# A state-space layer and its feed-forward stage on one core: the 16 tiles of the scan stage written out, with some steps of a tile and of a unit in other places

### Which function is being tuned?

```python
xn = layernorm(_layernorm(x), in_norm_alpha, in_norm_bias)
x_in, z = split(xn @ in_proj_w.T + in_proj_b)
x_conv = silu(depthwise_conv4(x_in) + conv_b)
Bm, Cm = split(x_conv @ x_proj_w.T + x_proj_b)
delta  = clip(softplus(x_conv @ dt_proj_w.T + dt_proj_b), 1e-4, 10)
for t in range(2048):                      # the scan
    dA = exp(clip(delta[t] * A, -10, 0))
    h  = dA * h + delta[t] * Bm[t] * x_conv[t]
    if t % 16 == 15:
        h = h * min(1, 10 / norm(h))       # norm over the 16 states
    y[t] = sum_n(Cm[t] * h) + D * x_conv[t]
out = (y * silu(z)) @ out_proj_w.T + out_proj_b
x = x + layernorm(residual + out, norm_alpha, norm_bias)
# second part: a gated feed-forward on _layernorm(x)
xk, xr = mixes of each step with the step before it
x = x + sigmoid(xr @ W_r) * (square(relu(xk @ W_k)) @ W_v)
```

### What does the change do?

The loop on the engines goes: all 20 rounds of `pipeline` are written out, so every semaphore value and address is a constant. In the scan stage's tile, ScalarE's copies of u (`split_u`) come ahead of the exponentials of slot 10, `conv_tap` ahead of `move_y` in chunk 5, `move_bc` goes from chunk 3 to chunk 4, the exponentials of slot 13 come ahead of the sigmoid of chunk 6, and one exponential of the 64 goes from slot 10 to slot 9 (the entry 29 of `PART` becomes 30). On TensorE the products for C stay in chunk 3, those for B go to chunk 4 ahead of `in_proj`, and the first half of `gather_y(2)` goes from chunk 4 to chunk 5. In the second stage ScalarE's `move_xf(j)` comes ahead of `norm1(j + 1)`. In the diff the functions of ScalarE's, then of TensorE's scan program, then of ScalarE's second stage are touched.

```diff
--- before.py
+++ after.py
@@ -54,7 +54,7 @@
     SLOTS = NCH * B
     KC = w["conv_w"].shape[2]
 
-    PART = (0, 3, 10, 16, 22, 27, 29, 32, 42, 48, 54, 60, 64)
+    PART = (0, 3, 10, 16, 22, 27, 30, 32, 42, 48, 54, 60, 64)
     PARTS = len(PART) - 1
     FIRST = SLOTS - PARTS
     GR = NCH // 2
@@ -153,12 +153,7 @@
 
         def pipeline(eng, body, last=None):
 
-            for i in range(-3, 3):
-                body(i, i % 2)
-            with eng.Fori(0, (NT - 6) // 2) as j:
-                body(2 * j + 3, 1)
-                body(2 * j + 4, 0)
-            for i in range(NT - 3, NT + 1):
+            for i in range(-3, NT + 1):
                 body(i, i % 2)
                 if i == NT - 1 and last is not None:
                     last()
@@ -516,6 +511,9 @@
                         squares(B * c)
                     if c == 0 and now:
                         exp_dt(0)
+                    if c == 5 and now:
+                        split_u(0)
+                        split_u(1)
                     new_decays(B * c)
                     if c == 2 and now:
                         exp_dt(1)
@@ -526,6 +524,8 @@
                         log_dt(0)
                     if c == 1 and soon:
                         norm2()
+                    if c == 5 and soon:
+                        conv_tap()
                     if final and 1 <= c <= EG:
                         move_y(c - 1)
                     elif old and not final and c in (1, 3, 5, 6):
@@ -536,24 +536,21 @@
                         move_xnt()
                     if c == 3 and now:
                         log_dt(1)
+                    if c == 4 and now:
                         move_bc()
                     if c == 4 and soon:
                         move_xin(0)
                         move_xin(1)
-                    if c == 5:
-                        if now:
-                            split_u(0)
-                            split_u(1)
-                        if soon:
-                            conv_tap()
                     if c == 6:
                         if inside(i, 3):
                             deviations(i + 3)
+                        new_decays(B * c + 1)
                         if soon:
                             sigmoid(0)
                             sigmoid(1)
                             sigmoid(2)
-                    new_decays(B * c + 1)
+                    else:
+                        new_decays(B * c + 1)
                     if c == 7 and inside(i, 3):
                         norm1(i + 3)
 
@@ -594,10 +591,12 @@
                                         xconv[:, k, :], start=(k == 0), stop=(k == EG - 1))
                     ins.then_inc(s_dt_ps, 1)
 
-                def bc_proj():
+                def c_proj():
                     pe.wait_ge(s_xnt, DT2 * (f1 + 1 if inside(i, 2) else NT))
                     for k in range(EG):
                         te.matmul(p_c[0:N, 0:B * T], w_bc[:, k, N:2 * N], xconv[:, k, :], start=(k == 0), stop=(k == EG - 1))
+
+                def b_proj():
                     for b in range(B):
                         for k in range(EG):
                             ins = te.matmul(p_c[:, B * T + b * N:B * T + (b + 1) * N], xconv[:, k, b * T:(b + 1) * T], w_bc[:, k, 0:N],
@@ -696,18 +695,18 @@
                         if old:
                             gather_y(1, 6, N)
                         if now:
-                            bc_proj()
+                            c_proj()
                     if c == 4:
+                        if now:
+                            b_proj()
                         if soon:
                             in_proj(0)
                             in_proj(1)
-                        if old:
-                            gather_y(2, 0, 8)
                     if c == 5:
                         if now:
                             turn_u()
                         if old:
-                            gather_y(2, 8, N)
+                            gather_y(2, 0, N)
                     if c == 6 and old:
                         gather_y(3, 0, N)
                     if c < NCH - 1 and inside(i, 0):
@@ -1166,10 +1165,9 @@
                     sqrt1(j + 1)
                 if has(j):
                     norm2(j)
+                    move_xf(j)
                 if has(j + 1):
                     norm1(j + 1)
-                if has(j):
-                    move_xf(j)
                 if has(j - 1):
                     sigmoid_r(j - 1)
                 if has(j + 3):
```

### What did one profiled run look like?

One profiled execution on the slowest core, in us unless ns is written; L12 is line 12 of the kernel. 1 busy time (PEld: TensorE's weight loads), 2 busy tenths in 40 slices (PEclk: granted clock), 3 DMA queues, 4 the chain that ended last, 5 costly groups with the idle time before them and its releaser, 6 DMA issues. The chain is left out here.

```text
span 1564.7 us, 19822 instructions
## 1 busy us (share of the span) xinstructions
PE 1177.4 (75%) x5440; PEld 965.0 (62%) x5440; DVE 1292.3 (83%) x1932; ACT 997.7 (64%) x2452; POOL 738.6 (47%) x427
## 2 busy tenths in 40 slices
PE   2453869695959595959595959595968696799986
PEld 1342757484847484748484848484847586677775
DVE  2479898989888888888889888888899865888885
ACT  3767676767666766676767666757666413777774
POOL 0036556564736374747474746474746661111110
PEclk8765888797978797979697979697979798999998
DMA  2242232314141314141314141414040453344410
GB/s 75 56 90 57 75 74 70 82 62 90 55 97 48 91 52 96 48 96 48 96 48 102 41 105 39 109 34 115 22 109 18 106 183 109 130 156 154 150 53 27
DMA packets 80245, 127.71 MB, mean 82 GB/s; under 512 B 22160, under 2 KB 44304, under 8 KB 80144
## 3 DMA queue, kind: packets, MB, share of 16 engines
q1 hardware_dynamic: 80144, 126.67, 30.0%
HBM read 71.04 MB, written 29.62 MB: 64 GB/s over the span
## 5 line engine op out<-in xcount | busy, mean ns | idle before, releaser
L316 POOL TENSOR_TENSOR sb_decay<-sb_decay,sb_c_ring 128x1024 f32<-128x1024 f32 x254 | 593.3, 2357 | 516.7 <-DVE sb_inj L889 516.7
L903 DVE TENSOR_TENSOR_SCAN sb_decay<-sb_decay,dbx 128x1024 f32<-128x1024 f32 x256 | 571.5, 2274 | 12.5 <-DVE dbx L892 1.0
L644 PE MATMUL p_y<-sb_decay,sb_ident 128*128 128x256 f32 x1920 | 450.5, 392 | 10.9 <-ACT sb_yo L453 10.9
L471 ACT ACTIVATE sb_decay<-sb_dt,sb_a_neg 128x256 f32<-128x256 f32 x1024 | 426.8, 496 | 0.0
L644 PEld LDWEIGHTS p_y<-sb_decay,sb_ident 128*128 128x128 f32 x1920 | 371.6, 196 | 69.8 <-ACT sb_yo L453 13.7
L580 PE MATMUL dbx<-sb_bd,sb_stack 48*128 48x256 f32 x1024 | 192.3, 323 | 223.8 <-DVE sb_decay L903 213.3
L580 PEld LDWEIGHTS dbx<-sb_bd,sb_stack 48*128 48x128 f32 x1024 | 149.9, 208 | 272.0 <-DVE sb_decay L903 237.9
L487 ACT ACTIVATE sb_sq<-sb_decay 128x64 f32<-128x64 f32 x256 | 78.6, 307 | 290.1 <-DVE sb_decay L903 288.4
L815 DVE TENSOR_SCALAR sb_decay<-sb_decay 128x768 f32<-128x768 f32 (+2 forms) x192 | 169.4, 882 | 27.7 <-ACT sb_decay L471 20.7
L593 PE MATMUL p_a<-sb_xconv,sb_w_dt 128*128 128x256 f32 x256 | 93.2, 527 | 74.4 <-DVE sb_xconv L782 74.4
L593 PEld LDWEIGHTS p_a<-sb_xconv,sb_w_dt 128*128 128x128 f32 x256 | 64.5, 264 | 92.9 <-DVE sb_xconv L782 40.8
(11 more groups left out here) (128 smaller groups left out, 1608.0 us busy)
## 6 DMA issues: line engine op xcount, KB each, us to landing
sb_c_ring<-c_d SPq DMA_DIRECT2D x128, 256.0 KB, 4.2
sb_stack<-sb_stage_hi SPq DMA_DIRECT2D x128, 66.0 KB, 2.4
sb_stack<-sb_stage_lo SPq DMA_DIRECT2D x128, 66.0 KB, 2.4
xc_d<-sb_xconv SPq DMA_DIRECT2D x16, 512.0 KB, 2.6
sb_stack<-sb_stage_hi SPq DMA_DIRECT2D x128, 64.0 KB, 2.3
y_d<-sb_yo SPq DMA_DIRECT2D x16, 512.0 KB, 3.2
sb_decay<-xc_d SPq DMA_DIRECT2D x16, 512.0 KB, 3.7
sb_decay<-y_d SPq DMA_DIRECT2D x16, 512.0 KB, 4.7
```

The lines of the kernel that those rows point to most:

```text
L316: pl.tensor_tensor(h, h, cc, ALU.mult).then_inc(s_p, 1)
L471: ins = sc.activation(decay[1 - par][:, :, :, m * CH:(m + 1) * CH], dt[:, e, :].rearrange("p (b c t) -> p b c t", b=B, t=CH), ACT.Exp, sca ...
L644: ins = te.matmul(p_y[:, 0:B * T], ident[:, :], decay[1 - par][:, :, :, m * CH:(m + 1) * CH], start=(n == 0), stop=(n == N - 1))
L903: v.tensor_tensor_scan(hh, hh, dbx[:, b, :], 0.0, ALU.mult, ALU.add).then_inc(s_scan, 1)
```

### What were the times without the change?

| | before |
|---|---|
| median of 3 runs | 1566.93 us (1566.40 to 1566.96) |
| the profiled execution's own time | 1566.61 us |
| its span in the trace | 1564.7 us |
| VectorE (DVE) busy | 1292.3 us, 83% |
| TensorE (PE) busy | 1177.4 us, 75% |
| ScalarE (ACT) busy | 997.7 us, 64% |
| GpSimd (POOL) busy | 738.6 us, 47% |
| DVE busy between 530 and 606 us | 67.67 of 76 us |
| DVE busy between 1290 us and the end | 208.33 of 274 us |
| granted TensorE clock, whole span | 0.855 |
| instruction queues of the DMA | 101 packets, 1.04 MB |

### What happened to the run time?

New time over old: 0.9555, so faster.

The changed kernel takes 1497.62 us (median of 4 runs, 1496.10 to 1498.02), against 1566.95 us of the kernel before on the same chip: a ratio of 0.9555, with a 95% interval of 0.9538 to 0.9571, that is 69.3 us less. The forecast was 1509 us, in a range of 1493 to 1531 us.

What follows compares the result with a forecast made beforehand. DVE was taken to set the pace in both stages, so only its waits count; 7 (loop) + 42 (scan moves) + 9 (second stage) = 58 us off 1566.9 gave 1509 us, range 1493 to 1531 us.

Steps and rivals of the forecast that it cites:

- The moves in the scan stage: Scan stage: reordering takes three DVE waits (chunks 4, 5, 7) of a tile, 2.9 us in 14.5 tiles, 42 us.
- The loop: Loop's way back: writing it out saves DVE about five crossings, 5 x 1.43, some 7 us; tiles keep their busy share.
- The second stage: Second stage: with move_xf ahead of norm1, ScalarE reaches the gate's sigmoids 0.57 us earlier in 16 rounds, 9 us.
- The way to the other side: Chunk 5: gather_y(2) before slot 12's dbx costs DVE 1 us a tile beyond savings, plus program stalls: 1585 us; slower 0.03.

### Why was the prediction right, and which term was off?

The forecast was 1509 us, 58 us less than before; 1497.6 us were measured, 69.3 us less. Its reading was that DVE sets the pace in both stages, so that only its waits count, and it summed three terms. Each of the three was a gain, as forecast, and the first, the moves in the scan stage, is most of it.

**The moves in the scan stage: forecast 42 us, measured 47 us. This is the main cause.** With nothing moved and all tiles written out the kernel took 1552.2 us; with everything but the second stage's move it took 1505.1 us. The difference of 47 us is what the moves within a tile gave. A typical tile went from 75.3 to 72.4 us, the 2.9 us that were forecast, in 14.5 tiles; but the mean of the tiles 3 to 12 went from 76.0 to 72.5 us, 3.5 us a tile. The largest part is the move of six exponentials ahead of the sigmoid: put back alone, it brought back a wait of 1.5 us for the squares in each tile and cost 24.0 us, 1.6 us in a typical tile. ScalarE waits for the convolution anyway at the new place, 2.5 us before the change. ScalarE's earlier copies of u took out a wait of 0.9 us (read from the traces, not run alone); with 0.35 us for the products for B the three make 2.9 us a typical tile. The other small moves (`conv_tap`, `move_bc`, one exponential to slot 9) were not run alone either.

What the forecast had no term for is `gather_y(2)` as a gain, and the two levels of TensorE's clock. With everything written out and nothing moved, DVE waited 1.2 to 2.7 us more for the dbx of chunk 5 in four of the ten tiles 3 to 12, 6.6 us in all. In these four, and in no other, TensorE's `in_proj` ran in part at the lower clock: in the worst tile its first eight matmuls took 3.78 us at a granted clock of 0.50, against 1.99 us at 1.00 in a tile without the wait. The first half of `gather_y(2)` followed before that dbx. The change takes this half out of chunk 4, and in the changed kernel the wait is in none of the ten tiles; in two of them there is instead one of 0.8 us in chunk 6, where the gather began at a granted clock of 0.50 and took 8.9 us instead of 7.1 us. In another tile `in_proj` ran at the lower clock (3.66 us for its first eight matmuls) and no wait came of it. The balance, 6.6 - 1.6 = 5.0 us, is the size of what 47 us are above the forecast 42 us. It is read from traces; `gather_y(2)` was not run alone.

Within this term one more step was wrong, and it was offset. The forecast let 0.2 to 0.5 us a tile come back from all three moves together. Moving the products for B behind the dbx on TensorE took out a wait of 1.27 us, and with them put back alone the kernel took 1502.7 us, only 5.0 us more. The clip of DVE behind the scans of chunk 4 took 0.93 us with the wait and 1.77 us without it: DVE came earlier and met GpSimd's instruction, which it had missed by 0.21 us. So it is in each of the tiles 3 to 12 (1.75 to 1.78 us against 0.93 to 0.94 us). That alone is 0.84 us a tile come back. It was made good by the waits themselves: written out, every tile has the wait of 1.1 to 1.7 us for this dbx, where the forecast had taken half of them at 0.66 us. So that the forecast 2.9 us and the typical tile's agree is in part luck. That the GpSimd instruction holds the clip up is argued. The Trainium skill, SBUF — State Buffer, section "Who interferes with whom", says that tensor_scalar can take a port pair which GpSimd also needs, and that the second to issue blocks until the first is done; by that rule the clip would end 0.93 us after GpSimd's end at 774.83 us, at 775.76 us, and it ended at 775.65 us, so the trace agrees.

**The loop: forecast 7 us, measured 14.7 to 17.2 us. This is the step that failed most.** The forecast priced writing out by one stop of DVE at the loop's way back, from the end of a pass to the start of the next (1.63 against 0.20 us), five times, and nothing else; it took the tiles in the loop for as fast as those outside, because their busy shares looked alike. Written out alone, with nothing moved, the kernel took 14.7 us less than the 1566.95 us of the kernel before (15.5 us less than its 1567.71 us in the same rounds), and with the loop put back into the changed kernel 17.2 us more. About half is the ways back: four stops, 7.0 us in all in the kernel before (1.58 to 2.04 us each) and 8.4 us with the loop put back (1.41 to 2.79 us). Net of the 0.2 us that the same place takes when written out, that is 6.2 and 7.6 us, near the 7 us forecast for five smaller ones. The other half had no price at all: in a tile whose wait values come from registers, the step on DVE from the addition to dbx to the scan takes 0.43 instead of 0.33 us, in six of its eight chunks; over the ten tiles of the loop the idle time ahead of the scans was 10.6 us, and 3.6 us in the changed kernel. That the registers are the reason is argued: no run has a loop without them. A loop of two passes of four tiles, with one way back, still cost 7.8 us, of which 2.6 us were the stop; what is left for the tiles is 0.5 to 0.8 us each in the two kernels with a loop. The changed kernel runs 1819 instructions fewer, some 180 for each tile of the old loop. The Trainium skill, Runtime: NRT & Kernel Launch, section "Instruction fetch mechanics", gives the fetch of a taken branch's target, when the target is not in what it has already fetched, as a reason why control flow at run time is expensive; the stops at the way back agree with that, but no run here shows that a fetch makes them.

**The second stage: forecast 9 us, measured 7.5 us.** The forecast did not take the wait of 1.64 us for the gain, since the gate behind it waits for ScalarE's sigmoids, which come earlier only by the time of the moved copy, 0.57 us. With ScalarE's old order put back alone the kernel took 1505.1 us; the round is 0.47 us shorter, and the wait of 1.35 us that now stands ahead of the gate is where the rest went. That DVE sets the pace is too simple here. From 1290 us on in the kernel before, TensorE is busy for 226.7 of 274 us and DVE for 208.3 us, so DVE is the busiest engine only in the scan stage; and what shortened the round was an earlier start of ScalarE's sigmoids, with DVE and ScalarE waiting for each other in every round.

**The way to the other side did not happen.** The feared loss was that TensorE has the whole of `gather_y(2)` ahead of the dbx of chunk 6. It does, and DVE waits for a dbx only 1.6 us in all in the ten tiles. Nor did the longer program bring stops: from 320 to 1020 us, DVE's waits that nothing explains are 6.5 us, all at the fill of 0.7 us a tile that was there before.

The sum closes: 1566.95 (before), 1552.2 (written out), 1505.1 (and the scan's moves), 1497.6 us (and the second stage's).

### What carries over to other kernels?

- Price a loop on the engines twice: the stop at each way back, and the longer steps of the busiest engine inside the loop. The second is read by comparing the same two instructions, start to start, in a tile inside and one outside the loop; busy shares hide it.
- A wait that a move takes out is worth only what the next wait leaves of it (0.47 us of 1.64 us here), and the engine that now comes earlier can run into another one's instruction (0.84 us of 1.27 us here). Follow the line on to the next few instructions, on GpSimd too.
- The cheapest place for movable work is ahead of a wait that its engine has anyway: six exponentials moved into ScalarE's idle time gave 24 us.
- Read an engine's slack at both levels of its clock. TensorE had room ahead of the dbx of chunk 5 in the tiles where its clock was high and none in four where it was low; one typical tile does not show this.

### What did the runs show of the hardware that was not expected?

- The stop at the way back is not of one size: 1.41, 1.84, 2.36 and 2.79 us in one execution with a loop of 5 passes. The fully written-out kernel has 0.20 us at the same place.
- With its wait values in registers, the step from the addition to the scan takes 0.09 to 0.10 us longer, in one and the same kernel; that it is the registers and not another thing of the loop is argued from where the change begins and ends, at the first and the last tile of the loop.
- A 128x1536 clip took 0.93 us alone and 1.77 us when it started 0.12 us into a GpSimd instruction of 1.07 us. The longer time shows as the clip's own duration, with no idle time ahead of it.
- In one execution the same eight matmuls of `in_proj` took 1.99 us at a granted clock of 1.00 and 3.78 us at 0.50.
